# The last step of three layer norms moves from VectorE to GpSimd, with a new list of items

## The chip, the cores and the metric

One core of one Trainium2 chip runs the whole program. Time is device microseconds of one execution. The engines are TensorE (PE), VectorE (DVE), ScalarE (ACT), GpSimd (POOL), and SyncE (SP), which here only issues DMAs. Each takes its instructions from its own queue in order; semaphores tie the queues together.

## The reference, cut to what matters

Input x is 32 sequences of 128 tokens with 128 features. All is float32.

```
y = mixture(x)             # 8 experts, 2 a token, and a shared one: (leaky(x Wg) * (x Wu)) Wd
x = x + y                  # kept as the residual xy
u = layernorm(y)           # norm "mix"; then convolution over 4 taps, silu, selective scan with 16 states
x2 = (x + y) + out_proj(scan * silu(res))
a = attention(layernorm(x2))   # norm "att"; 16 heads of 64, causal, bias, one null key
f = layernorm(a Wo)        # norm "ffn"
out = x2 + shared(f) + sum of 3 of 15 experts of f     # relu experts
```

A layer norm is (v - mean) * rstd over the 128 features of a token, with rstd = 1/sqrt(var + 1e-5). Gains and offsets are applied elsewhere, where ScalarE copies the transposed result.

## The kernel before

**Tiling.** The 32 sequences are worked in 8 groups of GB = 4. A group is a tile of 128 partitions (tokens of a sequence) by 4 x 128 features, or, transposed by TensorE, 128 features by T = 512 tokens. Every group passes five stages: mix (mixture), pre (convolution, step sizes), scan, att and ffn.

**The list.** ORDER is a text of 1379 items such as `mix.norm/3` (stage, item, group), with three `set` items for the constants. Each engine's block walks this one list and issues its share of each item; an item without a share there is passed over. So the list fixes the order within each queue, and stages of neighbouring groups are interleaved: while group g is in scan, group g-1 is in att and ffn, and group g+1 in mix. TensorE's results go to four PSUM banks (`work`) that rotate in the order of the list: a use waits (`take`) until the fourth use before it was read.

**The scan.** For state s of group g: GpSimd multiplies du by a row of b broadcast over the partitions (item b, "drive", L671, 128x1024); ScalarE makes the decay (item a); VectorE scans in two halves (item h, L1152) and multiplies by c (item r, "read", L1158); GpSimd adds the result to y_sum (item r too, L681). Three slots of `chain` rotate, so a drive waits for the sum three states back. The rows of b come from DRAM by SP's DMAs into four buffers of `b_wide`, each asked for when the drive four states back is done. At the group's end VectorE does y_sum * silu(res) (att.end, L1166), TensorE the projection (att.op), VectorE x2 (L1172). Its next group's scan starts once VectorE has du (pre.du, L1140).

**GpSimd** further has the residual sum xy (L661, 128x512) and, for each sequence, the division of the attention's exponentials by their sum (item N, L687, 128x2048).

**A norm** is an item that three engines share. VectorE: four bn_stats (L1032), four bn_aggr (L1036) into mv (mean, variance), then a wait for ScalarE's rstd, then four tensor_scalar over 128x128 each (L1043). ScalarE: Ln and Exp (L742, L744). TensorE then transposes the result (items mix.xnT, att.xn2T, ffn.xfT, L1292). The lines that move:

```
dve.wait_ge(*others.at("rstd", g))
if stage == "mix":
    dve.wait_ge(*pool_mix.at("xy", g))
elif stage == "att" and g:
    dve.wait_ge(*pe_att.at("xn2T", g - 1))
for b in range(GB):
    dve.tensor_scalar(dst[:, b, :], src[:, b, :], mv[stage][:, b, 0:1], rstd[stage][:, b:b + 1],
                      ALU.subtract, ALU.mult).then_inc(*mine.done(f"xn{b}", g))
```

The mix norm and the ffn norm are done in place (y_n, a_n), the att norm from x2_n to xn_n.

**The first group.** TensorE makes the router's logits (lgA), VectorE the router's weights in some 25 small instructions (`router`), TensorE transposes them (cwA, L1297), ScalarE copies them out; then come the gate and up products of the expert pairs (m0 to m3, L1301, each 128x128 by 128x512, in two passes), the shared pair (m4), and the weights' broadcasts (w0 to w3, L1331). VectorE multiplies gate by up (L1110) and by the broadcast (L1116). The product with the down weights (moe, L1343) ends the mixture. TensorE's wait for the gate weights' loads stands in m0 of group 0.

Of the kernel before, what the change touches and what calls it, by code (L numbers as in the profile page):

```python
# [58 lines left out]
class WorkBanks:  # L59
# [16 lines left out]
    mix.m3/1 scan.r2/0 mix.m4/1 mix.w3/1 scan.a3/0 scan.b5/0 scan.c3/0 mix.xT/2 scan.h3/0 scan.r3/0 scan.b6/0
    scan.a4/0 scan.h4/0 scan.a5/0 mix.moe/1 mix.xy/1 scan.h5/0 mix.norm/1 scan.c4/0 set.last scan.r4/0 scan.a6/0
    mix.lgA/2 mix.router/2 scan.b7/0 mix.xnT/1 scan.c5/0 scan.r5/0 pre.r1/0 scan.b8/0 scan.h6/0 scan.a7/0 pre.u0/1
    scan.c6/0 scan.r6/0 pre.su0/1 scan.h7/0 pre.u1/1 scan.b9/0 scan.c7/0 scan.r7/0 scan.a8/0 scan.b10/0 scan.h8/0
    scan.c8/0 scan.a9/0 scan.r8/0 pre.su1/1 scan.b11/0 pre.r0/1 scan.h9/0 scan.c9/0 scan.r9/0 scan.b12/0 scan.a10/0  # L80
    mix.cwA/2 scan.h10/0 mix.m0/2 scan.c10/0 scan.a11/0 mix.w0/2 scan.r10/0 pre.bc/1 scan.b13/0 pre.r1/1 scan.c11/0
    scan.h11/0 mix.m1/2 mix.m2/2 scan.a12/0 scan.r11/0 scan.h12/0 scan.a13/0 scan.c12/0 scan.b14/0 mix.w1/2 scan.r12/0
    scan.b15/0 scan.h13/0 pre.d/1 scan.c13/0 scan.rows/1 scan.r13/0 scan.a14/0 scan.c14/0 scan.h14/0 scan.r14/0
    scan.c15/0 scan.a15/0 scan.h15/0 scan.r15/0 mix.w2/2 pre.sp/1 pre.du/1 att.end/0 scan.b0/1 mix.m3/2 scan.skip/1
    scan.c0/1 mix.w3/2 scan.b1/1 scan.a0/1 att.op/0 att.norm/0 scan.h0/1 scan.r0/1 mix.m4/2 att.xn2T/0 att.q0/0
# [10 lines left out]
    mix.m3/3 scan.c14/1 scan.b15/1 att.N3/0 mix.m4/3 scan.a14/1 att.T2/0 scan.h14/1 scan.a15/1 att.V2/0 pre.r0/2
    scan.r14/1 scan.rows/2 scan.c15/1 att.W2/0 att.T3/0 scan.h15/1 scan.r15/1 att.end/1 pre.r1/2 pre.du/2 mix.w1/3
    mix.w2/3 scan.a0/2 att.op/1 scan.b0/2 att.V3/0 att.norm/1 att.W3/0 scan.c0/2 att.xn2T/1 ffn.norm/0 mix.xT/4
    scan.h0/2 att.q0/1 scan.b1/2 ffn.xfT/0 att.q1/1 ffn.lgD/0 ffn.router/0 scan.skip/2 att.q2/1 scan.r0/2 att.q3/1
    scan.a1/2 ffn.z15/0 mix.w3/3 scan.h1/2 att.q4/1 att.q5/1 att.q6/1 scan.b2/2 scan.c1/2 scan.b3/2 mix.lgA/4  # L100
# [5 lines left out]
    scan.b8/2 scan.a8/2 scan.r7/2 ffn.e8/0 att.S3/1 mix.router/4 scan.b9/2 ffn.e9/0 att.N2/1 pre.u0/3 scan.b10/2
    scan.c8/2 pre.u1/3 att.P3/1 scan.h8/2 scan.a9/2 scan.r8/2 pre.su0/3 ffn.e10/0 scan.c9/2 scan.h9/2 pre.su1/3
    ffn.e11/0 scan.r9/2 ffn.e12/0 scan.c10/2 scan.a10/2 scan.b11/2 scan.h10/2 scan.r10/2 scan.a11/2 ffn.e13/0
    scan.b12/2 pre.bc/3 att.W0/1 scan.c11/2 mix.cwA/4 scan.h11/2 att.V1/1 scan.a12/2 scan.b13/2 scan.r11/2 att.T2/1
    scan.h12/2 scan.a13/2 scan.b14/2 scan.c12/2 att.N3/1 att.W1/1 scan.r12/2 pre.d/3 scan.b15/2 scan.h13/2 scan.c13/2  # L110
    scan.r13/2 pre.sp/3 ffn.e14/0 scan.a14/2 scan.rows/3 scan.h14/2 scan.c14/2 mix.m0/4 mix.m1/4 scan.a15/2 scan.r14/2
    scan.h15/2 ffn.acc14/0 att.V2/1 mix.w0/4 pre.r0/3 pre.r1/3 scan.c15/2 scan.r15/2 pre.du/3 mix.m2/4 mix.m3/4
    mix.w1/4 ffn.fin/0 scan.b0/3 att.end/2 scan.a0/3 scan.h0/3 att.T3/1 att.W2/1 scan.skip/3 att.op/2 att.V3/1
    scan.b1/3 att.norm/2 mix.w2/4 scan.c0/3 att.W3/1 att.xn2T/2 scan.b2/3 ffn.norm/1 mix.m4/4 scan.a1/3 att.q0/2
    att.q1/2 scan.r0/3 ffn.xfT/1 att.mask/2 scan.c1/3 scan.h1/3 scan.a2/3 scan.b3/3 att.q2/2 ffn.lgD/1 scan.h2/3
    att.q3/2 mix.xT/5 ffn.router/1 scan.a3/3 att.q4/2 ffn.z15/1 att.q5/2 att.q6/2 att.q7/2 scan.r1/3 att.k/2 ffn.cwD/1
    scan.c2/3 scan.h3/3 scan.r2/3 scan.a4/3 mix.w3/4 att.v/2 att.S0/2 scan.b4/3 scan.h4/3 mix.moe/4 mix.lgA/5
    scan.b5/3 scan.a5/3 scan.c3/3 scan.r3/3 att.S1/2 mix.xy/4 scan.c4/3 ffn.acc-1/1 att.P0/2 ffn.e0/1 scan.b6/3
    scan.r4/3 ffn.e1/1 att.N0/2 ffn.e2/1 att.P1/2 scan.h5/3 ffn.e3/1 ffn.e4/1 mix.norm/4 scan.c5/3 ffn.e5/1 scan.a6/3
    att.N1/2 scan.r5/3 scan.b7/3 att.T0/2 scan.h6/3 mix.xnT/4 scan.c6/3 scan.a7/3 att.S2/2 ffn.e6/1 scan.b8/3  # L120
    scan.r6/3 att.V0/2 att.T1/2 scan.c7/3 scan.h7/3 scan.a8/3 scan.r7/3 att.P2/2 att.S3/2 scan.c8/3 scan.h8/3
    mix.router/5 scan.b9/3 scan.b10/3 att.N2/2 pre.u0/4 pre.su0/4 pre.u1/4 pre.su1/4 ffn.e7/1 scan.r8/3 ffn.e8/1
    scan.a9/3 scan.b11/3 scan.h9/3 mix.cwA/5 ffn.e9/1 scan.c9/3 ffn.e10/1 scan.a10/3 scan.r9/3 att.P3/2 ffn.e11/1
    scan.h10/3 scan.c10/3 ffn.e12/1 scan.a11/3 scan.b12/3 scan.r10/3 scan.b13/3 scan.h11/3 scan.a12/3 ffn.e13/1
    scan.c11/3 scan.r11/3 pre.bc/4 att.W0/2 scan.b14/3 scan.h12/3 att.V1/2 mix.m0/5 att.N3/2 scan.a13/3 scan.c12/3
    scan.r12/3 scan.h13/3 att.T2/2 scan.a14/3 pre.r0/4 ffn.e14/1 scan.rows/4 scan.h14/3 scan.b15/3 scan.c13/3 pre.r1/4
    scan.r13/3 mix.m1/5 scan.c14/3 scan.r14/3 scan.a15/3 scan.h15/3 ffn.acc14/1 pre.d/4 scan.c15/3 scan.r15/3 pre.sp/4
    ffn.fin/1 mix.w0/5 scan.a0/4 att.W1/2 scan.c0/4 att.end/3 att.V2/2 pre.du/4 mix.w1/5 mix.m2/5 att.op/3 mix.w2/5
    att.T3/2 scan.b0/4 scan.h0/4 scan.b1/4 scan.skip/4 att.norm/3 scan.a1/4 scan.b2/4 att.W2/2 scan.r0/4 scan.b3/4
# [1409 lines left out]
```

## Time and profile before

| | |
|---|---|
| median of 3 runs | 1080.2 us (1079.79 to 1080.53) |
| profiled execution | 1082.18 us, span 1080.3 us |
| PE busy | 943.2 us (87%), 5420 matmuls |
| DVE busy | 884.0 us (82%) |
| ACT busy | 729.2 us (68%) |
| POOL busy | 732.6 us (68%), 318 instructions |
| mean granted TensorE clock | 0.946 |

The span runs from the first to the last instruction. Busy time is that in which an instruction of the engine is under way; matmuls are pipelined, so a busy PE is not one at its peak. "Idle before" is the time for which an engine stood before an instruction, with what released it.

### The profile page before, as it was taken

To read this page: it belongs to the slowest core of one execution; us is meant where nothing else is said; L and a number is where in the kernel's file an instruction comes from. 1 tells how busy PE (TensorE), PEld (TensorE's weight loads), DVE (VectorE), ACT (ScalarE), POOL (GpSimd) and SP (SyncE) were. 2 spreads that over 40 slices of the span, in tenths; PEclk is the share of its full clock that TensorE was granted. 3 is DMA by queue.
4 is the path that set the end of the run, shared out by engine and by line. 5 is a ranking of instruction groups with operands and counts; after the bars stand their busy time and mean duration, and the time that the engine had idled before them with its cause. 6 is when DMAs were issued, how large, how long until landed. Compare 5 with 4: busy or idle time off the path is not lost. (4 is left out here: it accounts for less than half of the span.)

```text
span 1080.3 us, 17818 instructions
## 1 busy us (share of the span) xinstructions
PE 943.2 (87%) x5420; PEld 598.6 (55%) x5420; DVE 884.0 (82%) x2442; ACT 729.2 (68%) x1977; POOL 732.6 (68%) x318
## 2 busy tenths in 40 slices
PE   5785857779899999999999989998999889989978
PEld 2424314535565557556675556655665557657656
DVE  3368998988899999998998999988998799936333
ACT  2364755888688767786788667877777587836710
POOL 1056897888587967798588957894899779912200
PEclk9967859989999999999999999999999889989999
DMA  6420112101133113222222113311232222102123
GB/s 154 96 79 30 50 42 63 36 29 44 51 107 99 61 52 106 73 90 62 70 89 81 62 53 105 99 50 42 90 99 80 61 80 92 56 13 90 50 69 108
DMA packets 63863, 77.34 MB, mean 72 GB/s; under 512 B 13303, under 2 KB 31648, under 8 KB 63768
## 3 DMA queue, kind: packets, MB, share of 16 engines
q1 hardware_dynamic: 63768, 76.20, 23.0%
q8 instruction: 44, 0.72, 0.3%
q14 instruction: 51, 0.42, 0.1%
...
## 5 line engine op out<-in xcount | busy, mean ns | idle before, releaser
L681 POOL TENSOR_TENSOR y_sum<-y_sum,chain 128x1024 f32<-128x1024 f32 x128 | 302.7, 2364 | 116.2 <-DVE chain L1158 102.8
L671 POOL TENSOR_TENSOR chain<-du,b_wide 128x1024 f32<-128x1024 f32 x128 | 304.7, 2389 | 45.6 <-DVE du L1140 37.7
L1152 DVE TENSOR_TENSOR_SCAN chain<-decay,chain 128x512 f32<-128x512 f32 x256 | 297.5, 1204 | 14.7 <-POOL chain L671 9.0
L905 ACT ACTIVATE sc<-sc,neg_max 128x129 f32<-128x129 f32 x512 | 197.8, 392 | 15.7 <-DVE neg_max L1189 15.7
L851 ACT ACTIVATE decay<-delta,a_neg 128x508 f32<-128x508 f32 x256 | 168.9, 682 | 54.4 <-DVE chain L1152 52.6
L687 POOL TENSOR_TENSOR sc<-sc,den 128x2048 f32<-128x2048 f32 x32 | 115.5, 3610 | 85.5 <-DVE den L1196 85.5
L1466 PEld LDWEIGHTS ffn_sum<-f_w,fh 128*128 128x128 f32 x960 | 125.8, 194 | 76.2 <-issue 38.3
L1158 DVE TENSOR_TENSOR chain<-chain,c_wide 128x1024 f32<-128x1024 f32 x128 | 154.9, 1211 | 3.9 <-PE c_wide L1387 1.9
L1189 DVE CUSTOM_DVE_ANT_0 sc<-work,bias,s_null 128x128 f32<-128x128 f32 x512 | 141.2, 346 | 15.3 <-PE work L1432 15.1
L1466 PE MATMUL ffn_sum<-f_w,fh 128*128 128x128 f32 x960 | 131.6, 281 | 10.5 <-DVE fh L1218 10.4
L1301 PE MATMUL work<-xf_t,f_w 128*128 128x512 f32 x240 | 128.1, 618 | 3.1 <-DVE neg_max L1189 2.9
L1218 DVE SCALAR_TENSOR_TENSOR fh<-work,f_nb,cw_wide 128x512 f32<-128x512 f32 x120 | 87.8, 737 | 49.4 <-PE work L1301 39.5
L905 ACT ACTIVATION_READ_ACCUMULATOR sc<-sc,neg_max 128x1 f32 x512 | 97.5, 190 | 0.0
L1387 PE MATMUL c_wide<-bc,sel_bc 96*128 96x512 bf16 x128 | 52.0, 406 | 29.9 <-DVE chain L1158 29.0
L914 ACT ACTIVATE p_t<-work 128x512 f32<-128x512 f32 x128 | 66.1, 599 | 15.4 <-PE work L1443 15.3
L1460 PE MATMUL work<-w_o,o_t 128*128 128x128 f32 x512 | 66.7, 286 | 6.0 <-ACT o_t L922 4.0
L1460 PEld LDWEIGHTS work<-w_o,o_t 128*128 128x128 f32 x512 | 62.9, 199 | 13.1 <-issue 4.7
L1443 PE MATMUL work<-ident,sc 128*128 128x128 f32 x512 | 63.7, 275 | 6.3 <-POOL sc L687 2.2
L1432 PEld LDWEIGHTS work<-k_t,q_t 64*128 64x128 f32 x1024 | 68.2, 188 | 1.4
L1301 PE MATMUL work<-x2n_t,w_q 128*128 128x512 f32 x128 | 65.2, 634 | 3.7 <-ACT x2n_t L862 2.6
L1432 PE MATMUL work<-k_t,q_t 64*128 64x128 f32 x1024 | 67.9, 272 | 0.0
L1452 PE MATMUL work<-p_t,v_a 128*64 128x512 f32 x256 | 63.0, 607 | 3.2 <-DVE neg_max L1189 2.5
...
## 6 DMA issues: line engine op xcount, KB each, us to landing
b_wide<-b_dram SPq DMA_DIRECT2D x128, 256.0 KB, 3.2
cw_wide<-cw_dram SPq DMA_DIRECT2D x120, 256.0 KB, 3.4
x_n<-in_x_dram SPq DMA_DIRECT2D x8, 256.0 KB, 3.6
out_dram<-x_n SPq DMA_DIRECT2D x8, 256.0 KB, 2.2
...
bias<-in_fside_16xSxS_dram SPq DMA_DIRECT2D x4, 256.0 KB
...
```

Of the source, the lines that this page charges most:

```text
L671: pool.tensor_tensor(slot.rearrange("p (h t) -> p h t", h=2), du[:], b_wide[:, k % 4, :].unsqueeze(1).to_broadcast([P, 2, T]), ALU.mult).t ...
L681: pool.tensor_tensor(y_sum[:], y_sum[:], chain_slot(s, g), ALU.add).then_inc(*pool_scan.done(f"y{s}", g))
L687: pool.tensor_tensor(p, p, den[:, b % 2, :].unsqueeze(2).to_broadcast([P, NH, P]), ALU.mult).then_inc(*pool_att.done(f"pn_{b}", g))
L851: act.activation(decay[h][:].rearrange("p (b l) -> p b l", b=GB)[:, :, 1:], delta[:, g % 2, h, :].rearrange("p (b l) -> p b l", b=GB)[:, : ...
L905: ins = act.activation(sc[:, s, h, :], sc[:, s, h, :], ACT.Exp, bias=neg_max[:, s, h:h + 1], scale=-1.0, accum_out=den[:, s, h:h + 1])
L1152: dve.tensor_tensor_scan(half, decay[h][:], half, 0.0, ALU.mult, ALU.add).then_inc(*dve_scan.done(f"state{s}_{h}", g))
L1158: dve.tensor_tensor(halves, halves, c_wide[:].unsqueeze(1).to_broadcast([P, 2, T]), ALU.mult).then_inc(*dve_scan.done(f"read{s}", g))
L1189: ins = dve.tensor_tensor_reduce(out=sc[:, s, h, 0:P], in0=out_of(f"s{i}_{b}")[:, (h % 4) * P:(h % 4 + 1) * P], in1=bias[:, h, :], scale=1 ...
L1301: return pe.matmul(o[:], lhsT, rhs, start=True, stop=True)
L1432: last.append(pe.matmul(o[:, j * P:(j + 1) * P], q_t[r:r + 64, head_at(4 * quad + j) // 2, tok], k_t[r:r + 64, tok], start=False, stop=(j ...
L1460: ins = pe.matmul(o[:, 0:P], o_t[:, k, :], w_o[:, k, :], start=(k == 0), stop=(k == 7))
L1466: ins = pe.matmul(seq(ffn_sum, b), seq(hidden, b), weights, start=False, stop=stop, skip_group_check=True)
```

## The change

- The four tensor_scalar of each of the 24 norms (3 stages x 8 groups) are issued by GpSimd, with the same operands: one 128x128 input, and mean and rstd as scalars of each partition. Its queue takes over the wait for rstd; in mix it waits for its own xy too, in att for TensorE's transposes of the group before. VectorE keeps statistics and aggregation, and waits for rstd no more. TensorE's transposes wait for GpSimd's step.
- In group 0 the gate and up products m0 and m1 stand ahead of the routing transposes cwA on TensorE.
- The list has the same 1379 items in another order. They move by 2.8 places on average. Those that move most: mix.lgA/5 (48 later), pre.r1/0 (35 earlier), mix.w3/4 (33 earlier), mix.xT/3 (32 later), att.mask/5 (29 later), pre.r1/1 (26 later). GpSimd's own steps around the norms, in the new list:

```
mix:  xy/1 [norm/1] (set) r4/0 b7/0         xy/2 r5/1 [norm/2] b7/1         xy/3 r3/2 b6/2 r4/2 [norm/3] N1/1
      xy/4 r5/3 [norm/4] b7/3 N1/2          b7/4 N1/3 [norm/5] r5/4         N1/4 b9/5 [norm/6] r7/5      xy/7 [norm/7] b7/6
att:  b0/2 [norm/1]   b1/3 [norm/2] b2/3    b1/4 [norm/3] b2/4    b2/5 [norm/4] r0/5   b0/6 [norm/5] b1/6   b2/7 [norm/6] r0/7
ffn:  att.norm/1 [norm/0] b1/2    b2/3 [norm/1] r0/3    b3/4 r1/4 [norm/2] b4/4    r0/5 [norm/3] b3/5    b1/6 [norm/4] b2/6
      b3/7 [norm/5] r1/7          r15/7 [norm/6] att.norm/7 N0/7            N3/7 [norm/7]
```

```diff
-    set.mix mix.xT/0 mix.lgA/0 mix.router/0 mix.cwA/0 mix.m0/0 mix.w0/0 mix.m1/0 mix.m2/0 mix.m3/0 mix.w1/0 mix.w2/0
-    mix.w3/0 mix.m4/0 mix.moe/0 mix.xy/0 set.scan mix.norm/0 mix.xT/1 mix.xnT/0 mix.lgA/1 mix.router/1 pre.u0/0
...
+    set.mix mix.xT/0 mix.lgA/0 mix.router/0 mix.m0/0 mix.m1/0 mix.cwA/0 mix.m2/0 mix.w0/0 mix.m3/0 mix.w1/0 mix.w2/0
+    mix.w3/0 mix.m4/0 mix.moe/0 set.scan mix.xy/0 mix.norm/0 mix.xT/1 mix.xnT/0 mix.lgA/1 pre.u0/0 pre.su0/0 pre.u1/0
...
-NORM_V = [f"{w}{b}" for w in ("st", "mv", "xn") for b in range(GB)]
+NORM_V = [f"{w}{b}" for w in ("st", "mv") for b in range(GB)]
+NORM_P = [f"xn{b}" for b in range(GB)]
...
 POOL_STEPS = {
-    "mix": {"xy": ["xy"]},
+    "mix": {"xy": ["xy"], "norm": NORM_P},
     "scan": {**{f"b{s}": [f"drive{s}"] for s in range(NS)}, **{f"r{s}": [f"y{s}"] for s in range(NS)}},
-    "att": {f"N{b}": [f"pn_{b}"] for b in range(GB)},
+    "att": {"norm": NORM_P, **{f"N{b}": [f"pn_{b}"] for b in range(GB)}},
+    "ffn": {"norm": NORM_P},
 }
...
+                elif item == "norm":
+                    src, dst = {"mix": (y_n, y_n), "att": (x2_n[:, g % 2], xn_n), "ffn": (a_n, a_n)}[stage]
+                    pool.wait_ge(*act_s[stage].at("rstd", g))
+                    if stage == "mix":
+                        pool.wait_ge(*pool_mix.at("xy", g))
+                    if stage == "att" and g:
+                        pool.wait_ge(*pe_att.at("xn2T", g - 1))
+                    for b in range(GB):
+                        pool.tensor_scalar(dst[:, b, :], src[:, b, :], mv[stage][:, b, 0:1], rstd[stage][:, b:b + 1],
+                                           ALU.subtract, ALU.mult).then_inc(*pool_s[stage].done(f"xn{b}", g))
...
                 for b in range(GB):
                     dve.bn_aggr(mv[stage][:, b, :], stats[stage][:, b, :]).then_inc(*mine.done(f"mv{b}", g))
-                dve.wait_ge(*others.at("rstd", g))
-                if stage == "mix":
-                    dve.wait_ge(*pool_mix.at("xy", g))
-                elif stage == "att" and g:
-                    dve.wait_ge(*pe_att.at("xn2T", g - 1))
-                for b in range(GB):
-                    dve.tensor_scalar(dst[:, b, :], src[:, b, :], mv[stage][:, b, 0:1], rstd[stage][:, b:b + 1],
-                                      ALU.subtract, ALU.mult).then_inc(*mine.done(f"xn{b}", g))
...
-                    pe.wait_ge(*dve_mix.at(f"xn{GB - 1}", g))
+                    pe.wait_ge(*pool_mix.at(f"xn{GB - 1}", g))
...
-                    pe.wait_ge(*dve_att.at(f"xn{GB - 1}", g))
+                    pe.wait_ge(*pool_att.at(f"xn{GB - 1}", g))
...
-                    pe.wait_ge(*dve_ffn.at(f"xn{GB - 1}", g))
+                    pe.wait_ge(*pool_ffn.at(f"xn{GB - 1}", g))
```

## Rows read from the trace of the kernel before

**Rows 1.** The page: busy us by engine; granted clock in 40 slices; one DMA issue.
```profile
PE 943.2 (87%) x5420; PEld 598.6 (55%) x5420; DVE 884.0 (82%) x2442; ACT 729.2 (68%) x1977; POOL 732.6 (68%) x318
...
PEclk9967859989999999999999999999999889989999
...
b_wide<-b_dram SPq DMA_DIRECT2D x128, 256.0 KB, 3.2
```

**Rows 2.** Windows, the long stretch: length, busy of PE, PEld, DVE, ACT, POOL, clock, DMA.
```profile
267.00:948.90 681.90, 637.23 (x3887) 416.20 (x3886) 626.12 (x1717) 514.48 (x1433) 544.65 (x221) 0.98 0.24 76
```

**Rows 3.** Waits in 267 to 948.9 us: us in total, times, longest.
```profile
DVE chain L1152 <- POOL chain L671: 7.6, 9, 1.7
DVE a_n L1043 <- ACT rstd_ffn L744: 6.0, 6, 3.0
...
PEld ffn_sum L1466 <- DVE fh L1218: 31.5, 39, 2.1
```

**Rows 4.** Windows, later parts of the fifth and eighth scan, columns as in rows 2.
```profile
553.00:615.00 62.00, 60.48 (x325) 36.52 (x324) 57.53 (x133) 48.16 (x125) 54.87 (x24) 1.00 0.24 79
...
877.00:949.00 72.00, 65.19 (x445) 46.13 (x443) 67.06 (x167) 55.62 (x184) 68.94 (x28) 0.95 0.26 88
```

**Rows 5.** Groups by line, one of three alike: busy us, mean ns, idle before.
```profile
L1043 DVE TENSOR_SCALAR a_n<-a_n,mv_ffn,rstd_ffn 128x128 f32<-128x128 f32 x32 | 9.0, 344 | 7.2 <-ACT rstd_ffn L744 7.2
```

**Rows 6.** Timeline, where the sixth scan begins: start us, us, instruction, idle before.
```profile
614.98 7.92 POOL L671 TENSOR_TENSOR chain<-du,b_wide 128x1024 f32<-128x1024 f32 x3 [1.16 <-DVE du L1140]
...
623.14 1.11 DVE L1043 TENSOR_SCALAR xn_n<-x_n,mv_att,rstd_att 128x128 f32<-128x128 f32 x4 [0.60 <-ACT rstd_att L744]
...
629.04 2.35 POOL L681 TENSOR_TENSOR y_sum<-y_sum,chain 128x1024 f32<-128x1024 f32 x1 [6.14 <-DVE chain L1158]
```

**Rows 7.** Groups of POOL by line: busy us, mean ns, idle before.
```profile
L671 POOL TENSOR_TENSOR chain<-du,b_wide 128x1024 f32<-128x1024 f32 x128 | 304.7, 2389 | 45.6 <-DVE du L1140 37.7
...
L661 POOL TENSOR_TENSOR x_n<-x_n,y_n 128x512 f32<-128x512 f32 x8 | 10.2, 1274 | 34.4 <-ACT y_n L774 34.4
...
L636 POOL TENSOR_SCALAR_AFFINE_SELECT ident<-ident 128x128 f32<-128x128 f32 x1 | 0.3, 292 | 0.2 <-POOL ident L634 0.2
```

**Rows 8.** Timeline around the mix norm of group 7.
```profile
779.55 2.36 POOL L681 TENSOR_TENSOR y_sum<-y_sum,chain 128x1024 f32<-128x1024 f32 x1
780.71 0.86 DVE L1032 BATCH_NORM_STATS2 stats_mix<-y_n 128x6 f32<-128x128 f32 x4
...
782.59 1.12 DVE L1043 TENSOR_SCALAR y_n<-y_n,mv_mix,rstd_mix 128x128 f32<-128x128 f32 x4 [0.60 <-ACT rstd_mix L744]
...
783.95 3.61 POOL L687 TENSOR_TENSOR sc<-sc,den 128x2048 f32<-128x2048 f32 x1 [2.04 <-DVE den L1196]
```

**Rows 9.** Timeline of the start.
```profile
6.17 0.51 SPq L569 DMA_DIRECT2D sw_down<-in_L_cond_sw_down_dram  x1
...
15.87 0.58 PE L1297 MATMUL work<-ident_bf,cw 128*24 128x128 bf16 x4 [4.44 <-DVE cw L1094]
...
16.39 2.08 PE L1301 MATMUL work<-x_t,w_gate 128*128 128x512 f32 x2
...
18.26 1.91 PE L1301 MATMUL work<-x_t,w_up 128*128 128x512 f32 x2
...
22.45 1.02 PE L1301 MATMUL work<-x_t,w_gate 128*128 128x512 f32 x2
...
23.31 1.02 PE L1301 MATMUL work<-x_t,w_up 128*128 128x512 f32 x2
...
27.86 1.02 PE L1301 MATMUL work<-x_t,sw_up 128*128 128x512 f32 x2
```

**Rows 10.** Timeline of the tail.
```profile
951.99 1.11 DVE L1043 TENSOR_SCALAR a_n<-a_n,mv_ffn,rstd_ffn 128x128 f32<-128x128 f32 x4 [0.60 <-ACT rstd_ffn L744]
...
955.68 1.11 DVE L1043 TENSOR_SCALAR xn_n<-x_n,mv_att,rstd_att 128x128 f32<-128x128 f32 x4 [0.65 <-ACT rstd_att L744]
...
1033.90 1.16 PE L1466 MATMUL ffn_sum<-f_w,fh 128*128 128x128 f32 x8 [0.91 <-DVE fh L1218]
```

More of the change, by code:

```diff
@@ L76 @@
[L76 to L85, printed above, removed]
@@ L96 @@
[L96 to L100, printed above, removed]
@@ L106 @@
[L106 to L129, printed above, removed]
-    scan.h1/4 att.V3/2 mix.m3/5 att.W3/2 att.xn2T/3 ffn.norm/2 scan.c1/4 scan.r1/4 scan.a2/4 mix.m4/5 mix.xT/6
@@ new lines @@
+    mix.moe/1 scan.b6/0 mix.xy/1 scan.c4/0 scan.h4/0 scan.a5/0 mix.norm/1 mix.lgA/2 scan.h5/0 mix.router/2 set.last
+    scan.r4/0 scan.a6/0 mix.xnT/1 scan.c5/0 scan.h6/0 scan.b7/0 scan.r5/0 pre.u0/1 scan.c6/0 scan.a7/0 pre.su0/1
+    scan.r6/0 scan.h7/0 scan.b8/0 pre.u1/1 scan.b9/0 scan.c7/0 scan.r7/0 scan.a8/0 scan.h8/0 pre.r0/1 pre.su1/1
+    scan.c8/0 mix.m0/2 scan.r8/0 scan.a9/0 scan.h9/0 scan.b10/0 pre.bc/1 scan.b11/0 scan.c9/0 scan.r9/0 scan.c10/0
+    scan.a10/0 scan.h10/0 scan.r10/0 scan.a11/0 scan.h11/0 scan.a12/0 scan.b12/0 scan.b13/0 scan.c11/0 scan.r11/0
@@ new lines @@
+    att.V2/0 scan.c15/1 att.T3/0 att.W2/0 scan.r15/1 att.end/1 pre.r1/2 pre.du/2 scan.rows/2 scan.b0/2 scan.a0/2
+    att.op/1 att.V3/0 att.norm/1 mix.w1/3 att.W3/0 att.xn2T/1 ffn.norm/0 mix.xT/4 att.q0/1 att.q1/1 scan.b1/2
+    ffn.xfT/0 scan.skip/2 scan.h0/2 scan.c0/2 mix.w2/3 ffn.lgD/0 ffn.router/0 scan.r0/2 att.q2/1 att.q3/1 scan.b2/2
+    scan.a1/2 ffn.z15/0 att.q4/1 mix.w3/3 scan.h1/2 scan.b3/2 att.mask/1 att.q5/1 scan.c1/2 scan.r1/2 att.q6/1
+    att.q7/1 scan.a2/2 mix.lgA/4 scan.h2/2 ffn.cwD/0 att.k/1 scan.c2/2 scan.a3/2 scan.b4/2 att.v/1 scan.r2/2 att.S0/1
@@ new lines @@
+    mix.m0/4 mix.m1/4 scan.a15/2 scan.h15/2 scan.c15/2 att.V2/1 scan.r15/2 mix.m2/4 scan.a0/3 mix.w0/4 mix.m3/4
+    att.T3/1 scan.skip/3 att.end/2 pre.du/3 scan.b0/3 scan.b1/3 mix.w1/4 att.op/2 att.norm/2 scan.h0/3 att.W2/1
+    att.V3/1 scan.c0/3 mix.w2/4 scan.b2/3 mix.w3/4 scan.a1/3 att.W3/1 att.xn2T/2 ffn.norm/1 scan.r0/3 mix.m4/4
+    att.q0/2 scan.h1/3 ffn.xfT/1 scan.a2/3 att.mask/2 att.q1/2 att.q2/2 scan.b3/3 att.q3/2 scan.h2/3 ffn.lgD/1
+    ffn.router/1 att.q4/2 scan.c1/3 scan.a3/3 att.q5/2 att.q6/2 att.q7/2 scan.r1/3 scan.h3/3 att.k/2 mix.xT/5
@@ new lines @@
+    scan.c13/4 scan.r13/4 scan.rows/5 att.W1/3 mix.m1/6 scan.c14/4 scan.h14/4 scan.b15/4 scan.r14/4 att.V2/3
+    scan.a15/4 att.T3/3 scan.c15/4 scan.h15/4 scan.r15/4 mix.m2/6 mix.w1/6 scan.a0/5 ffn.e14/2 scan.c0/5 att.W2/3
+    pre.du/5 att.end/4 ffn.acc14/2 mix.w2/6 ffn.fin/2 scan.b0/5 att.mask/4 mix.m3/6 att.V3/3 scan.b1/5 scan.h0/5
+    scan.b2/5 scan.a1/5 scan.skip/5 att.op/4 att.norm/4 scan.r0/5 mix.w3/6 att.W3/3 mix.m4/6 att.xn2T/4 mix.xT/7
+    ffn.norm/3 att.q0/4 att.q1/4 scan.h1/5 scan.a2/5 scan.h2/5 att.q2/4 ffn.xfT/3 att.q3/4 att.q4/4 ffn.lgD/3
@@ new lines @@
+    att.V1/4 scan.c13/5 scan.b14/5 pre.d/6 scan.h13/5 scan.r13/5 pre.sp/6 ffn.e14/3 att.W1/4 scan.b15/5 scan.c14/5
+    scan.a14/5 att.T2/4 scan.h14/5 scan.a15/5 ffn.acc14/3 att.V2/4 scan.rows/6 scan.r14/5 scan.h15/5 scan.a0/6
+    ffn.fin/3 scan.c15/5 scan.r15/5 att.end/5 att.T3/4 pre.du/6 mix.m2/7 scan.b0/6 att.W2/4 att.op/5 att.V3/4
+    scan.c0/6 att.norm/5 scan.skip/6 mix.w2/7 scan.b1/6 att.W3/4 att.xn2T/5 ffn.norm/4 pre.r0/6 scan.b2/6 scan.h0/6
+    mix.m3/7 pre.r1/6 mix.w3/7 ffn.xfT/4 scan.a1/6 att.q0/5 att.q1/5 scan.r0/6 scan.h1/6 mix.m4/7 ffn.lgD/4 att.q2/5
@@ L444, in mixture_block_kernel @@
         dve_mix, dve_pre, dve_scan, dve_att, dve_ffn = (dve_s[st] for st in STAGES)
[L445 removed]
+        pool_mix, pool_scan, pool_att, pool_ffn = (pool_s[st] for st in ("mix", "scan", "att", "ffn"))
         released = {
```

190 lines of the change are left out of this document (102 added, 88 removed).

## The prediction

> **What bounds the kernel now.** I read the page first: VectorE is busy 82% of the span, TensorE 87%, GpSimd and ScalarE 68% each [rows 1]. A mean over stages with different limits says little, so I cut the span by the scans: GpSimd's first scan product comes at 63.3 us, the third scan starts at 267, the last ends at 948.9, and a tail of 131.4 us has none. In the long stretch, 681.9 us, TensorE is busy 637.2 (93.4%), VectorE 626.1 (91.8%), GpSimd 544.7 (79.9%) [rows 2].
>
> Then the waits in that stretch. VectorE has no large one: its longest totals are 7.6 us for GpSimd's products and 6.0 us for ScalarE's 1/std of ffn, a wait just before the instruction that the change moves. TensorE's weight loads wait 31.5 us for VectorE's expert product [rows 3]. So others wait for VectorE more than it for them, and TensorE has little room behind it.
>
> Third, parts of a scan. The second half of the fifth (553 to 615) has TensorE at 60.48 of 62.00 us and GpSimd at 54.87 (88%); the end of the eighth has GpSimd at 68.94 of 72.00 (96%) [rows 4]. GpSimd's room is where a scan begins, seen below.
>
> **What the change frees on VectorE.** A norm's last step is four instructions of some 344 ns, together 1.11 us, after 0.60 us in which VectorE stands for 1/std [rows 5, 6]. 24 norms x 1.71 = 41 us leave its queue. By their starts three lie in the tail, two in the first 93 us, two at 166 and 202 us, and 17 in the long stretch: six of att and six of ffn where a scan begins, five of mix near its middle.
>
> **What it costs on GpSimd.** The trace has no such instruction there, so I bound it. From below: GpSimd's select over 128x128 takes 292 ns. From above: its two-input operations take 1274 ns at 512 columns and 2389 at 1024, 2.18 ns a column, so 128 would take 1274 - 384 x 2.18 = 437 ns [rows 7]. The new one has one wide input, like the select, and two scalars a partition more: I take 350 ns, 1.4 us a norm, 34 us for 24 (28 to 42). A fixed price for the scalars is shown by no row; the whole 512-column sum, 1.27 us, is the far end: 5.1 us a norm, 87 us for the 17 of the long stretch, against 681.9 - 544.7 = 137 us of idle GpSimd.
> The Trainium skill, GPSIMD Engine Reference, 4.1 Engine selection, says that work with one input runs there at roughly line rate, and with two some 2x slower than on VectorE. The two-input rows fit (2.18 ns a column), and the select fits a single input. With a line rate of 1.2 GHz an estimate would be 107 ns plus a fixed part, below 350; the sum would not move, as these microseconds are hidden.
>
> **Where a scan begins** (norms of att and ffn). From 614.98 GpSimd does three products, up to 622.90, then stands 6.14 us for VectorE's first read-out; 1/std of att is there just before 623.14 [rows 6]. In the new list att's norm stands behind one to three such products (the eighth behind none), ffn's up to four GpSimd steps later. Behind two products (5.3 us) it is at the head at 620.3, waits 2.8, runs 1.4, and the third product ends at 626.9, ahead of the sum that starts at 629.04. Queued behind the waiting norm are that product, which VectorE's third scan step wants only after two scans and a read-out, the first sum, and, released by the product, SP's load of the next row. A row lands in 3.2 us [rows 1] and has four buffers, so 4 us of delay are hidden. TensorE's transposes get their input 1.4 instead of 1.11 us after 1/std, under its other matmuls. GpSimd's share costs nothing here; without the idle time it would be 12 x 1.4 = 17 us.
> VectorE's 12 x 1.71 = 20.5 us can't all shorten the stretch, with TensorE at 93.4%. The busiest part shows 97.5% [rows 4]; at that share its 637.2 us need 653, a gain of 29 at most. From below the gain is nothing, where TensorE's order and its four rotating banks decide. Between such ends I take half of the 20.5: 10 us.
>
> **The mix norm** falls where GpSimd fills up. Near 780 us a scan sum ends at 781.91, 1/std is there at about 782.55, and GpSimd stands until 783.95 [rows 8]. A norm behind that sum waits 0.6, runs 1.4 and is hidden. Where no idle time follows, GpSimd is 2.1 us later, and VectorE is freed of 1.71. Six mix norms count (at 202 and the five); I set gain against loss, 0 (from -6 x 1.7 = -10 to +6 x 3.3 = +20, see the slower rival).
>
> **The start.** TensorE has the logits at 11.43 us and stands 4.44 for the router on VectorE, does the routing transposes, and begins the gate matmuls at 16.39. Two passes over 512 columns take 1.87 us there (16.39 to 18.26), 0.93 each; later two take 0.86 (22.45 to 23.31), 0.43 each [rows 9]. The granted clock is 0.9 or more in the first two slices [rows 1], so these slow passes aren't the throttle's; their ratio is about that of 1.2 to 2.4 GHz, and TensorE was idle before them. The last weights they need are asked for at 6.17 us [rows 9]; with 3.2 us to land they are there at 11.4. In the new list chunks 0 and 1 (8 passes) run under the router. All slow they end at 18.9, all fast at 14.9; five slow and three fast give 17.4. Behind them stay transposes 0.6, chunks 2 and 3 3.4, the shared pair 1.7, broadcasts 1.2: 6.9, plus 0.3 of waits, 24.6 instead of 28.9. Gain 4.3 (2.8 to 5.9, the latter since the router's result comes at 15.7 anyway). What follows up to the first product at 63.3 is one chain of norm, convolution and step sizes, and moves along; the first norm costs 0.3 more.
>
> **The tail.** VectorE's ffn scaling from 951.99 stands ahead of x2, and so of att's, from 955.68; x2 comes 1.11 us earlier, and the att scaling, now 0.3 longer, ends 0.7 earlier. The last norm holds up an expert product for which TensorE waits 0.91 us [rows 10]. I take 1 us (0 to 1.8).
>
> **The rest of the list** moves by 2.8 places on average; the largest are mix.lgA/5 (48 later), pre.r1/0 (35 earlier) and mix.xT/3 (32 later, with SP's load of x). No DMA is added. I see no wait that these moves meet or cure: 0, with some 5 us either way.
>
> **Sum.** The profiled execution took 1082.18 us (span 1080.3, 1.9 around it); the median of the runs is 1080.2, 2.0 less. -4.3 - 10 - 1 = -15.3: 1066.9 on the profile's scale, 1064.9 on that of the runs. I say 1065.
>
> **Rivals.**
> - TensorE bounds the long stretch and VectorE's relief becomes idle time. For it: 93.4% busy, 97.5% at best. Against: its 31.5 us of waits for VectorE. Start and tail alone: 1080.2 - 5.3 = 1075. Chance 0.19.
> - VectorE's relief pays up to TensorE's limit: 4.3 + 29 + 1 = 34, 1046. For it: VectorE's lack of waits. Against: GpSimd at 96% late in a scan. Chance 0.10.
> - Slower: the mix norm stops GpSimd. If it comes to the head as the statistics start, it waits the 1.9 us from 780.71 to 782.59 and runs 1.4: 3.3 a norm, and in the full parts nothing returns it, as the scan's next product and sum are queued behind. Six such are 19.8 - 15.3 = +4.5: 1085. It decides from 15.3 / 6 = 2.6 us a norm, or from about 640 ns an instruction without any wait. Against: for groups 2 to 6 the new list puts one or more GpSimd steps between residual sum and norm. Chance 0.23.
> - The relief goes into collisions on SBUF. Three products take 7.92 us from 614.98, where three means are 3 x 2.39 = 7.17 [rows 6, 7]: 0.75 us lost while VectorE multiplies two SBUF tensors. It has 16 such wide instructions, so 12 us at most, and the gains are eaten: 1080. Against: most collisions exist already. Chance 0.05.
> The skill's Perfetto Trace Analysis, Optimizing Scalar/DVE Operations, speaks for this last one: as the two engines share a read port of SBUF, moving work between them might not help. The stretched trio agrees that there is sharing, and shows it small.
>
> **How the numbers follow.** The forecast has 0.43, own range 1057 to 1073. The range 1050 to 1086 leaves out about half of the full relief and of the slower case, 0.17. Within 0.2%, 2 us, about what a measurement can tell: collisions and the edges of two others, 0.08. Slower 0.22, faster 0.70.
>
> **What would show it.** The start: GpSimd's new instructions at 290 to 440 ns and its first scan product near 59 us. The relief: VectorE busy some 27 us less (three kinds, 9.0 us each [rows 5]), its waits for 1/std gone, the long stretch shorter by some 10. Wrong on the slow side: GpSimd waits for 1/std over 15 us in all, or over 640 ns an instruction. Wrong in the middle: TensorE near 97% of a stretch of the same length.

## The result and the profile after

The changed kernel takes 1098.9 us (median of four runs, 1098.5 to 1102.3) where the kernel before takes 1080.0 beside it (four runs). The ratio is 1.018, 95% interval 1.017 to 1.020: slower by some 19 us, against a forecast of 1065 and a range that ended at 1086. The forecast missed in sign, and the range missed the time.

The page after: span, busy us by engine, granted clock in 40 slices. The rows of before are in [rows 1].

```profile
span 1097.0 us, 17816 instructions
PE 947.4 (86%) x5420; PEld 604.1 (55%) x5420; DVE 856.7 (78%) x2346; ACT 727.0 (66%) x1975; POOL 805.5 (73%) x414
PEclk9886769989999999999899999999999899989989
```

VectorE's work shrinks by 27.3 us, as forecast. GpSimd's grows by 72.9, where 34 was forecast. The 96 new instructions by tile (busy us, mean ns, then the idle time before them and its releaser):

```profile
L684 POOL TENSOR_SCALAR y_n<-y_n,mv_mix,rstd_mix 128x128 f32<-128x128 f32 x32 | 25.1, 801 | 2.2 <-ACT rstd_mix L756 2.0 <-POOL x_n L663 0.2
L684 POOL TENSOR_SCALAR a_n<-a_n,mv_ffn,rstd_ffn 128x128 f32<-128x128 f32 x32 | 25.0, 796 | 18.8 <-ACT rstd_ffn L756 18.8
L684 POOL TENSOR_SCALAR xn_n<-x_n,mv_att,rstd_att 128x128 f32<-128x128 f32 x32 | 25.0, 796 | 9.3 <-ACT rstd_att L756 9.3
```

One takes 797 ns, not 350. A norm costs GpSimd 3.1 us, and 24 cost 75. Who stands for whom, in the whole span (us in total, times, longest):

```profile
DVE fh L1222 <- PE work L1305: 55.8, 35, 10.5
PE work L1296 <- POOL a_n L684: 13.7, 7, 3.0
PE work L1296 <- POOL xn_n L684: 11.6, 5, 4.1
```

TensorE's transposes now stand for GpSimd's new instructions. VectorE's wait for TensorE's expert products was 39.5 us in the whole span before, so it has grown too, but not by GpSimd's doing: it is 53.8 and 53.6 us in two kernels below that have the new list, one with the scaling on VectorE, one with a cheaper scaling on GpSimd. Begin of the sixth scan, the place of [rows 6] (start, duration, instruction, idle before it):

```profile
624.59 7.92 POOL L673 TENSOR_TENSOR chain<-du,b_wide 128x1024 f32<-128x1024 f32 x3 [1.16 <-DVE du L1144]
633.37 0.21 ACT L756 ACTIVATE rstd_att<-rstd_att 128x4 f32<-128x4 f32 x1
633.68 3.13 POOL L684 TENSOR_SCALAR xn_n<-x_n,mv_att,rstd_att 128x128 f32<-128x128 f32 x4 [1.17 <-ACT rstd_att L756]
636.96 0.63 PE L1296 MATMUL work<-ident,xn_n 128*128 128x128 f32 x4 [1.97 <-POOL xn_n L684]
637.62 0.69 ACT L874 ACTIVATE x2n_t<-work,cols 128x512 f32<-128x512 f32 x1 [2.86 <-PE work L1296]
638.46 1.95 PE L1305 MATMUL work<-x2n_t,w_q 128*128 128x512 f32 x4 [0.43 <-ACT x2n_t L874]
```

GpSimd is ready in time: it stands 1.17 us for 1/std, which is the idle time that I had counted as cover. But the scaling starts with 1/std, and from there it lies on a chain: scaling, TensorE's transposes, ScalarE's copy, the first query product. TensorE's queue is in order, so its 1.97 us before the transposes are lost to all that is queued behind. At the same place before, it stood too, 1.08 us for VectorE's scaling:

```profile
624.40 0.63 PE L1292 MATMUL work<-ident,xn_n 128*128 128x128 f32 x4 [1.08 <-DVE xn_n L1043]
```

I cut both spans where the third scan's du starts and where the eighth scan's product with res_s starts, so that both stretches hold the same work (the columns of [rows 2]; the third last is the granted clock as a share of full speed). The first is the kernel before, the second the one after:

```profile
265.96:948.97 683.01, 638.04 (x3892) 417.05 (x3892) 627.16 (x1718) 515.50 (x1435) 544.69 (x221) 0.99 0.24 76
```
```profile
261.30:964.11 702.81, 644.64 (x3896) 421.02 (x3896) 607.79 (x1650) 515.40 (x1435) 595.88 (x289) 0.98 0.25 74
```

The part ahead is 4.7 us shorter, the stretch 19.8 longer (702.81 - 683.01), the tail 1.6 longer (132.9 against 131.3): +16.7, the difference of the spans. TensorE's share falls from 93.4% to 91.7% and VectorE's from 91.8% to 86.5%; neither is the bound more than before. GpSimd's is 84.8%. TensorE has the same matmuls in both stretches. It is idle 58.2 instead of 45.0 us, 13.2 more, and busy for 6.6 us longer, at a mean granted clock of 0.98 against 0.99. So not all of the loss is standing: a part is TensorE running at its lower clock.

### The profile page after: what moved, and what is told of

The parts are those of the page before. It is cut to its first block and busy times, and to the rows that moved or that the text cites. A ratio compares the mean times of both kernels' runs of the same rounds, so it can differ in the third digit from the quotient of the medians.

```text
span 1097.0 us, 17816 instructions
## 1 busy us (share of the span) xinstructions
PE 947.4 (86%) x5420; PEld 604.1 (55%) x5420; DVE 856.7 (78%) x2346; ACT 727.0 (66%) x1975; POOL 805.5 (73%) x414
## 5 line engine op out<-in xcount | busy, mean ns | idle before, releaser
L1470 PEld LDWEIGHTS ffn_sum<-f_w,fh 128*128 128x128 f32 x960 | 123.2, 192 | 70.1 <-issue 39.5
L1470 PE MATMUL ffn_sum<-f_w,fh 128*128 128x128 f32 x960 | 129.2, 278 | 6.2 <-DVE fh L1222 5.9
L1447 PE MATMUL work<-ident,sc 128*128 128x128 f32 x512 | 66.1, 283 | 8.1 <-POOL sc L699 4.8
L1305 PE MATMUL work<-x2n_t,w_q 128*128 128x512 f32 x128 | 68.8, 668 | 2.6 <-ACT x2n_t L874 2.6
L1447 PEld LDWEIGHTS work<-ident,sc 128*128 128x128 f32 x512 | 59.2, 146 | 18.8 <-POOL sc L699 9.5
L1464 PE MATMUL work<-w_o,o_t 128*128 128x128 f32 x512 | 64.4, 280 | 3.1 <-ACT o_t L934 2.2
```

Of the source, the lines that this page charges most:

```text
L1305: return pe.matmul(o[:], lhsT, rhs, start=True, stop=True)
L1447: ins = pe.transpose(seq(o, j), sc[:, b % 2, 4 * i + j, 0:P], ident[:])
L1464: ins = pe.matmul(o[:, 0:P], o_t[:, k, :], w_o[:, k, :], start=(k == 0), stop=(k == 7))
L1470: ins = pe.matmul(seq(ffn_sum, b), seq(hidden, b), weights, start=False, stop=stop, skip_group_check=True)
```

## The experiments

Ratios are to runs of the kernel before on the same chip, whose medians were 1079.4 (with the first four), 1078.2 (the next four) and 1080.0 us (the last four). The kernel after was not timed again with them.

**The two halves of the change.** First the new list alone, with VectorE scaling as before.

```diff
+def on_pool(stage, g):
+    return False          # the new list; VectorE issues the scaling, as before
```

> The new list, with the norms' last step back on VectorE. Theory M (the move is what costs: GpSimd's new instructions last 797 ns instead of the 350 that I took, and its queue fills): without the move the new list keeps the gain of the start, about 3 us, and loses where the scaling now delays VectorE at places chosen without it: 1074 to 1082 us. Theory L (the new order is the worse one, whatever engine scales): it keeps most of the loss, 1090 us or more.

Measured: 1126.7 us, ratio 1.044 (1.041 to 1.047). VectorE's scaling by tile, where the means were 342 to 356 ns before:

```profile
L1064 DVE TENSOR_SCALAR y_n<-y_n,mv_mix,rstd_mix 128x128 f32<-128x128 f32 x32 | 30.4, 1009 | 11.9 <-ACT rstd_mix L763 8.1 <-POOL x_n L668 3.8
L1064 DVE TENSOR_SCALAR xn_n<-x_n,mv_att,rstd_att 128x128 f32<-128x128 f32 x32 | 18.4, 635 | 6.7 <-ACT rstd_att L763 6.7
L1064 DVE TENSOR_SCALAR a_n<-a_n,mv_ffn,rstd_ffn 128x128 f32<-128x128 f32 x32 | 13.5, 483 | 4.8 <-ACT rstd_ffn L763 4.8
```

The costliest place in time (start, duration):

```profile
706.76 2.35 POOL L700 TENSOR_TENSOR y_sum<-y_sum,chain 128x1024 f32<-128x1024 f32 x1
707.74 7.57 DVE L1064 TENSOR_SCALAR y_n<-y_n,mv_mix,rstd_mix 128x128 f32<-128x128 f32 x4 [0.60 <-ACT rstd_mix L763]
709.08 3.60 POOL L706 TENSOR_TENSOR sc<-sc,den 128x2048 f32<-128x2048 f32 x1
712.65 2.33 POOL L678 TENSOR_TENSOR chain<-du,b_wide 128x1024 f32<-128x1024 f32 x1
```

The number fits the theory that blamed the list, but not for its reason. The four instructions that take 1.11 us elsewhere take 7.57 while GpSimd works on the sum, the attention's division and a product. They end at 715.31, just behind the product's end at 714.98. It looks as if VectorE's instruction has to wait for GpSimd's running one. Two later runs test that.

Then the move alone: the old list, with GpSimd scaling.

```diff
+def on_pool(stage, g):
+    return True           # the old list; GpSimd issues the scaling (subtract, multiply)
```

> The old list, with the norms' last step on GpSimd. Theory M: at least the loss of the changed kernel, 1097 to 1108 us, since the old list leaves GpSimd less room at the norms. Theory L: close to the kernel before, 1076 to 1084 us.

Measured: 1131.4 us, ratio 1.048 (1.045 to 1.050), over 20 us above what even the theory that blamed the move had. Either half alone costs about 50 us, and both together 19. The list and the engine aren't two terms that can be added.

**The first group alone.** The kernel before, with m0 and m1 ahead of cwA in group 0 and nothing else.

```diff
-    set.mix mix.xT/0 mix.lgA/0 mix.router/0 mix.cwA/0 mix.m0/0 mix.w0/0 mix.m1/0 mix.m2/0
+    set.mix mix.xT/0 mix.lgA/0 mix.router/0 mix.m0/0 mix.m1/0 mix.cwA/0 mix.m2/0 mix.w0/0
```

> The kernel before with one thing moved in its list: chunks 0 and 1 of the first group ahead of the routing transposes. My prediction took 4.3 us for it (2.8 to 5.9). The changed kernel has its first du 2.75 us earlier, with 2.0 us more in its scaling on GpSimd (3.13 against 1.11), which says about 4.8 us for this edit at du; how much of that is left at the end depends on the first scan: theory S (a shift at the start shifts all): 1075 to 1077 us. Theory W (it is absorbed by waits of the first scan): 1079 to 1081 us.

Measured: 1075.9 us (11 runs), ratio 0.997 (0.996 to 0.998). The first du starts at 58.02 instead of 61.98 us, and 3.5 us reach the end.

**What the instruction costs, and why.** Instructions of GpSimd added at the very start, where it has nothing else to do: subtract then multiply with two scalars of a partition, with one, with constants, over 32, 128 and 512 columns.

```diff
+for w in (32, 128, 512):
+    for s1, s2 in ((one, two), (one, 2.0), (2.0, 3.0)):
+        pool.tensor_scalar(dst[:, 0:w], src[:, 0:w], s1, s2, ALU.subtract, ALU.mult)
```

> The kernel before with 18 more instructions on GpSimd in its idle time at the start, on a scratch area that nothing uses yet: scaling of 32, 128 and 512 columns with two scalars a partition, with one, and with constants, a sum of two inputs of 128 columns and a product of 512 with a broadcast. Theory F (reading scalars of a partition has a fixed price): 32 columns with two scalars cost at least 500 ns, constants about 250, and 512 columns with two scalars under 1.5 us. Theory R (the scaling is slow per column, whatever its scalars): 512 columns take about 4 times 128, 2.5 us or more, with constants too. The time of the kernel stays at 1080 us within 2.

Measured, each row two instructions one behind the other (the row of 512 columns: one):

```profile
4.82 0.92 POOL L663 TENSOR_SCALAR y_sum<-y_sum,eps_col,big_col 128x32 f32<-128x32 f32 x2
...
7.61 1.57 POOL L663 TENSOR_SCALAR y_sum<-y_sum,eps_col,big_col 128x128 f32<-128x128 f32 x2
...
12.13 2.07 POOL L663 TENSOR_SCALAR y_sum<-y_sum,eps_col,big_col 128x512 f32<-128x512 f32 x1
...
18.39 0.87 POOL L665 TENSOR_TENSOR y_sum<-y_sum 128x128 f32<-128x128 f32 x2
```

The price of 797 ns is there (1.57 us for two) while VectorE has no instruction under way, so it is no contention with VectorE. Neither expectation held: 32 columns take 0.46 us each, so the price isn't a fixed one (128 columns to 512 add 1.28 us, 3.3 ns a column), and 512 columns stay under the 2.5 us of the other theory. With constants for both scalars 512 columns still take 1.92. An addition with two wide inputs of 128 columns is cheaper, 0.87 for two. That leaves the operations. The same probe with other pairs:

```diff
+for w, ops in ((128, (A, M)), (128, (M, A)), (128, (M, M)), (128, (S, M)), ...):   # add, mult, subtract
+    pool.tensor_scalar(dst[:, 0:w], src[:, 0:w], one, two, *ops)
```

> The kernel before with scalings of scratch columns on GpSimd in its idle time at the start: 128, 32 and 512 columns with two scalars a partition, in the pairs add-multiply, multiply-add, multiply-multiply and subtract-multiply, and a subtraction of a broadcast column over 512. Theory P: the first three pairs take under 450 ns at 128 columns, subtract-multiply about 790 as before. Theory R (a scaling has its price whatever the operations): all near 790.

Measured, one instruction a row: add-multiply, multiply-add and subtract-multiply over 128 columns, then the same three over 512.

```profile
4.82 0.45 POOL L663 TENSOR_SCALAR y_sum<-y_sum,eps_col,big_col 128x128 f32<-128x128 f32 x1
5.79 0.45 POOL L663 TENSOR_SCALAR y_sum<-y_sum,eps_col,big_col 128x128 f32<-128x128 f32 x1
7.94 0.80 POOL L663 TENSOR_SCALAR y_sum<-y_sum,eps_col,big_col 128x128 f32<-128x128 f32 x1
...
11.24 0.77 POOL L665 TENSOR_SCALAR y_sum<-y_sum,eps_col,big_col 128x512 f32<-128x512 f32 x1
12.10 0.77 POOL L665 TENSOR_SCALAR y_sum<-y_sum,eps_col,big_col 128x512 f32<-128x512 f32 x1
12.97 2.07 POOL L665 TENSOR_SCALAR y_sum<-y_sum,eps_col,big_col 128x512 f32<-128x512 f32 x1
```

In this instruction the pair that begins with a subtraction is what is dear: 0.80 against 0.45 us at 128 columns, 2.07 against 0.77 at 512. Multiply-multiply over 128 columns costs as the cheap ones do, 0.88 us for two. As an operation with two wide inputs a subtraction is not dear: 512 columns less a broadcast column took 1.08 us, and times one 1.04. Other pairs with a subtraction were not run. (x - mean) * rstd is also (x + (-mean)) * rstd, and ScalarE can turn the sign of the four means while the norm waits anyway.

**The whole change with the cheap pair.** This asks whether the price was the fault.

```diff
+                act.activation(mv[stage][:, :, 0], mv[stage][:, :, 0], copy, scale=-1.0)   # between Ln and Exp
...
-                                           ALU.subtract, ALU.mult).then_inc(*pool_s[stage].done(f"xn{b}", g))
+                                           ALU.add, ALU.mult).then_inc(*pool_s[stage].done(f"xn{b}", g))
```

> The changed kernel, with (x + (-mean)) * rstd on GpSimd in place of (x - mean) * rstd; ScalarE negates the 4 means of a partition between its Ln and its Exp. Theory P (the 797 ns of a subtract-then-multiply are the loss, and another pair of operations is cheaper): the instruction falls to 300 to 450 ns, GpSimd is relieved of 24 x 1.5 us or so, and the time comes to 1062 to 1080 us, on the gaining side of the kernel before. Theory F (the new list has been fitted to slow scalings, so cheaper ones change little): 1092 to 1099. If the instruction stays near 797 ns the pair of operations is not the cause.

Measured: 1067.6 us (4 runs), ratio 0.988 (0.984 to 0.992). It was run again with the last four kernels, as all_add: 1069.8 us (6 runs), 0.991 (0.989 to 0.992). It is faster than both kernels.

> The changed kernel with add-multiply in all norms once more, with more rounds and beside the two that split it. 1064 to 1070, a ratio of 0.985 to 0.992 to the kernel before.

In its profile the instruction takes 452 ns, and 24 norms 42 us of GpSimd instead of 75. One tile's row, then the sixth scan's begin, then the stretch of the same work:

```profile
L691 POOL TENSOR_SCALAR y_n<-y_n,mv_mix,rstd_mix 128x128 f32<-128x128 f32 x32 | 14.0, 454 | 2.2 <-ACT rstd_mix L765 2.0 <-POOL x_n L668 0.2
```
```profile
620.54 1.75 POOL L691 TENSOR_SCALAR xn_n<-x_n,mv_att,rstd_att 128x128 f32<-128x128 f32 x4 [1.17 <-ACT rstd_att L765]
622.43 0.63 PE L1315 MATMUL work<-ident,xn_n 128*128 128x128 f32 x4 [0.59 <-POOL xn_n L691]
```
```profile
261.72:938.77 677.05, 631.23 (x3896) 413.19 (x3896) 608.93 (x1651) 515.14 (x1452) 572.52 (x289) 1.00 0.26 77
```

At the sixth scan TensorE stands 0.59 us instead of 1.97: the 1.38 us that the scaling is shorter (1.75 against 3.13). The ratios are apart by 0.0277 (1.0183 - 0.9906), 30 us, for 33 us of GpSimd.

How 33 us of a third engine become 30 us of time is seen in TensorE. Its waits for the two begin-of-scan norms in the whole span, where the kernel with the dear pair has 13.7 and 11.6 us:

```profile
PE work L1315 <- POOL a_n L691: 5.4, 5, 1.6
PE work L1315 <- POOL xn_n L691: 5.4, 6, 2.6
```

The stretches differ by 25.8 us (702.81 - 677.05). TensorE is idle for 12.4 of them and busy for 13.4 more, with the same 3896 matmuls. Where that comes from shows at an ffn norm, first with the dear pair, then with the cheap one (the window is 7 us behind the transposes; the third last number is the granted clock):

```profile
519.27 3.14 POOL L684 TENSOR_SCALAR a_n<-a_n,mv_ffn,rstd_ffn 128x128 f32<-128x128 f32 x4
522.55 0.63 PE L1296 MATMUL work<-ident,a_n 128*128 128x128 f32 x4 [2.60 <-POOL a_n L684]
526.50 3.62 PE L1305 MATMUL work<-x2n_t,w_q 128*128 128x512 f32 x4
523.50:530.50 7.00, 7.00 (x18) 3.96 (x17) 4.25 (x24) 3.29 (x7) 3.53 (x2) 0.55 0.00 1
```
```profile
512.81 0.63 PE L1315 MATMUL work<-ident,a_n 128*128 128x128 f32 x4
516.16 1.88 PE L1324 MATMUL work<-x2n_t,w_q 128*128 128x512 f32 x4
513.80:520.80 7.00, 5.74 (x22) 2.96 (x23) 6.19 (x26) 4.78 (x11) 3.50 (x2) 1.00 0.00 0
```

TensorE has stood 2.60 us for GpSimd, then its granted clock is 0.55 over 7 us, so for most of them at the lower of its two levels (1.2 and 2.4 GHz), and the same four matmuls of the query product take 3.62 us instead of 1.88. Read in slices of 1 us, the granted clock falls like this in eight places of the stretch with the dear pair, in four of them at the end of a wait of 1.6 to 2.6 us for GpSimd's scaling. With the cheap pair it falls in one (in the trace of its first run in three), and before the change in four. No run separates what the clock costs from what the waits cost.

The other path, GpSimd's own products coming late to VectorE, is not seen: that wait is 8.4 us in the whole span with the dear pair, 10.1 with the cheap one and 9.0 before.

**The move alone with the cheap pair** (the old list):

> The old list with the scaling on GpSimd, with add and multiply as in the run beside it. Against the 1131 us of the old list with the slow scaling. Theory P: 24 x 1.5 = 36 us less at GpSimd, so 1085 to 1105. Theory F, for this list: it was not fitted to the scaling on GpSimd at all, so most of the 52 us stay: 1115 or more.

Measured: 1092.9 us, ratio 1.012 (1.009 to 1.015), 38 us under the move with the dear pair, and still slower than before. There GpSimd's norms wait for 1/std (whole span):

```profile
POOL xn_n L691 <- ACT rstd_att L765: 22.8, 8, 5.0
POOL a_n L691 <- ACT rstd_ffn L765: 22.3, 4, 14.7
```

In the new list with the same pair these are 12.4 and 18.6 us. In a_n the difference is one wait in the tail (14.7 against 11.7), so it is at the att norm that GpSimd stands longer. I read it so that the old list puts this norm too early for an engine that has a sum queued behind it; no run moves the norm alone. The new list is worth 23 us to this move (1092.9 - 1069.8), 3.5 of them the start.

**Collisions.** VectorE scales again, in a form that also writes out an accumulator. It leaves out the multiplication by rstd, and pays an accumulator read of 83 ns an instruction.

```diff
-dve.tensor_scalar(dst[:, b, :], src[:, b, :], mv[stage][:, b, 0:1], rstd[stage][:, b:b + 1], ALU.subtract, ALU.mult)
+dve.tensor_scalar(dst[:, b, :], src[:, b, :], mv[stage][:, b, 0:1], None, ALU.subtract, ALU.add,
+                  accum_out=stats[stage][:, b, 5:6])
```

In the new list:

> The new list with the scaling on VectorE, in a form that subtracts the mean and sums into a scratch column in place of the multiplication by rstd, which it leaves out. Theory C (the 1127 us of the new list with the scaling on VectorE come from scalings that wait for GpSimd's running instruction, since both want the same way to SBUF, and this accumulating form doesn't want it): the scalings are all near 340 to 400 ns where they took up to 3643, VectorE is busy 30 us less, and the time falls to 1080 to 1095. Theory O (the order itself is what costs): 1115 or more, with the scalings short or long.

Measured: 1090.2 us, ratio 1.010 (1.007 to 1.014), 36 us under the new list with the ordinary form. Of its 96 scalings none takes over 349 ns, where the ordinary form took up to 3643 (shortest, median, longest; the first row is of the new list with that form):

```profile
L1064 DVE TENSOR_SCALAR y_n<-y_n,mv_mix,rstd_mix x32: 333/341/3643, 32.9 to 830.3; 128x128 f32<-128x128 f32 x32
L1064 DVE TENSOR_SCALAR_CACHE_REDUCE y_n<-y_n,mv_mix x32: 340/343/349, 32.9 to 797.5; 128x128 f32<-128x128 f32 x32
```

In the old list:

> The old list with VectorE's scaling in the accumulating form (leaves out the multiplication by rstd), as in the new list beside it, where it took 37 us off. Theory C (in the old list GpSimd already stands when VectorE scales, all but two of the 96 scalings take under 350 ns, so there is nothing to remove): 1074 to 1082, the same as the kernel before; it costs VectorE 83 ns an instruction more, 8 us of its time. Theory O (the accumulating form is a gain in itself): 1065 or less.

Measured: 1079.7 us (11 runs), ratio 1.000 (0.998 to 1.002). In the old list VectorE's scaling met GpSimd nearly nowhere: 96 instructions with medians of 341 ns, the two longest 745 and 441. GpSimd stands idle while VectorE scales at both places shown [rows 6, 8]; I read that time as room, and it was also the gap in which VectorE went undisturbed. The Trainium skill, SBUF — State Buffer, Who interferes with whom, says that the port pair which these engines share is an exclusive lock, and that tensor_scalar can contend for it, but not the form that also writes out its accumulator; both new-list runs agree, with up to 3.64 us for one instruction against 349 ns.

**Which norms pay the price.** The whole change, with the dear pair left in some stages only.

```diff
-ALU.add, ALU.mult
+ALU.add if stage == "mix" else ALU.subtract, ALU.mult      # slow_begin: att and ffn dear, 16 norms
+ALU.subtract if stage == "mix" else ALU.add, ALU.mult      # slow_mix: mix dear, 8 norms
```

> Add-multiply (448 ns) for the mix norms alone; the 16 att and ffn norms, near the start of a scan, take subtract-multiply (797 ns), 1.39 us more a norm on GpSimd, 22 us in all. Between the changed kernel (all slow, 1098.9) and that with all fast (1067.6), 31 us for 33 us of GpSimd. Theory H (my prediction: where a scan begins GpSimd's idle time hides the scaling, and near its middle it does not): 1067 to 1075. Theory E (each us on GpSimd costs alike, wherever it is): 1085 to 1092.

Measured: 1092.2 us (5 runs), ratio 1.011 (1.008 to 1.013), +22.4 on all_add for 16 x 1.39 = 22.2 us of GpSimd. Its waits:

```profile
PE work L1315 <- POOL a_n L691: 14.9, 7, 3.0
PE work L1315 <- POOL xn_n L691: 12.1, 5, 4.1
```

> The converse: the 8 mix norms take subtract-multiply, 11 us more of GpSimd in all, att and ffn norms add-multiply. Theory H: all of the 31 us are here: 1090 to 1099. Theory E: 1075 to 1081.

Measured: 1077.0 us (11 runs), ratio 0.998 (0.997 to 1.000), +7.2 for 8 x 1.39 = 11.1 us. The norms where a scan begins pay in full, those of mix by about two thirds. The intervals of the ratios leave each of these some 3 us, so the two shares are hardly apart; what slow_begin refutes is that the norms at a scan's begin cost nothing. That is the opposite of where I had put the danger. Against all_add TensorE's waits for these two steps grow by 16.2 us in slow_begin (27.0 against 10.8).

## Why the prediction was wrong

**Point by point.** The sum by parts, the first three columns from the cuts above (the part ahead, the stretch, the tail), in us:

| | ahead | stretch | tail | sum |
|---|---|---|---|---|
| forecast | -4.3 | -10 | -1 | -15.3 |
| after (profiled span) | -4.7 | +19.8 | +1.6 | +16.7 |
| after with the cheap pair | -4.2 | -6.0 | -1.5 | -11.7 |

- **The start** (-4.3) was right in mechanism and near in size: alone it gives 3.5. In the kernel after, du of the first scan starts at 59.23 us instead of 61.98; with the cheap pair it is 57.97, the rest being the longer first norm. So the -4.7 of the table is near by luck: only 2.75 of it are there at that du, the rest comes in the first two scans.
- **VectorE's relief.** Its busy time falls by 27.3 us, as the 27 said, and its waits for 1/std are gone. That it shortens the stretch by 10 is not shown. With the cheap pair the stretch is 6.0 us shorter than before, but TensorE is idle in it as long as before (45.8 against 45.0 us); it is its busy time that is 6.8 shorter, at a granted clock of 1.00 against 0.99. That may be chance in part, as the kernel before took from 1075.3 to 1083.0 us in its own runs. What the choice of engine is worth shows in the new list: with the cheap pair on GpSimd it takes 21 us less than with VectorE scaling free of collisions (ratios 0.9906 and 1.0104), up to 8 of them the accumulator reads.
- **The price of the instruction** is the step that failed. I took 350 ns by the select (292) and the two-input operations (437), and measured is 797; even the cheap pair (452) is above my upper row. My rows had other operations: I bounded by width and by the number of inputs, and the price hangs on the operation. The far end, 1.27 us, held it, but I gave it no part in the range. The Trainium skill's rule that one-input work goes at roughly line rate there (GPSIMD Engine Reference, 4.1 Engine selection) didn't move the sum; the probe disagrees with it for a subtraction (2.07 - 0.80 = 1.27 us for 384 more columns) and bears it out better for add-multiply (0.77 - 0.45 = 0.32 us).
- **"GpSimd's share costs nothing here"** is the second step that failed, and it made the first expensive. The idle time before the norm is cover for what GpSimd can do ahead of 1/std. The scaling can't: it starts with 1/std and ends on a chain that TensorE, in order, is waiting for. I had written that TensorE's transposes would lie under its other matmuls. They don't: TensorE stands 25.3 us for the att and ffn scalings after (13.7 + 11.6), 10.8 with the cheap pair, and 4.8 for VectorE's before; and its clock falls more often, a cost that I had no term for. Of the 33 us by which the dear pair is above the cheap one, about 30 reached the end, 22 of them here.
- **The mix norm**, my slower rival, had the right sign and a criterion that was met (797 is over 640). Its formula with 797 ns, six norms at 3.2 us without any wait, gives 19.1 - 15.3 = +3.8, 1084. It has only a part of the loss: slow_mix puts 7 us on these norms, slow_begin 22 on the others.
- **The rest of the list** (0, some 5 either way) was wrong as a term. With VectorE scaling free of collisions the new list costs 11 us over the old (ratios 1.0104 and 0.9999), with GpSimd scaling by the cheap pair it gains 23. With the cheap pair the parts add up near the forecast (-11.7 against -15.3), but since this term was wrong by more than that difference, and the relief isn't shown, the nearness says nothing for the sum.
- **Collisions** I gave 0.05 and 12 us at most. The kernel after shows none at the scaling: GpSimd's takes the 797 ns of the probe, and VectorE's instruction is gone. But in the new list they cost 36 us when it stays. A rival about them was right in kind and far too small, and it concerned a kernel other than this one.
- **GpSimd's waits for 1/std** came to 30 us (18.8 + 9.3 + 2.0), twice my bound of 15. They are not the cause: the cheap pair, faster than before, has 33.
- **TensorE as the bound** did not come about: 91.7% of the stretch, under the 97% that I named.
- **GpSimd's first scan product** came at 60.5 us, not near 59; with the cheap pair at 59.3.

**What stays open.** How much of the loss is TensorE's lower clock and how much its standing was not separated. Why the mix norms pay two thirds and not all or nothing was not taken apart. Nor was it tried how far a list made for the cheap pair would go; this one is that of the change.
